# First experts of a gated two-layer model: alternating the two layers' products by chunk

## What was changed

TensorE goes by steps: step m does first-layer chunk m (of 72) and then second-layer chunk m - 5, and the search's totals, the choice, the tie ranks, the gate transposes and the bias products are put between steps. GpSimd makes low halves chunk by chunk, and low weights in two parts. Buffers are released by chunk instead of by slot; ScalarE splits an expert's weights after the second chunk of a slot and copies a slot's output out after the third of the next. In the search, two steps on VectorE become tensor_scalar with one tensor operand, the others being per-partition scalars. VectorE's list is the same work in nearly the same order. Instructions that only tracked copies which no slot made are gone.

```diff
-        CHUNKS = 2 * FC
-        total_at = [3 + 2 * CHUNKS * r // 3 for r in range(ROUNDS)]
-        choose_at = total_at[-1] + 5
-        turn_at = choose_at + 15
-        CHOOSE, TURN = choose_at // CHUNKS, turn_at // CHUNKS
+        CH, LAG = SLOTS * FC, 5
+        total_at = [5 + 8 * r // 3 for r in range(ROUNDS)]
+        choose_at = total_at[-1] + 2
+        rank_at, turn_at, bias_at = choose_at + 1, choose_at + 10, choose_at + 14
+        TURN = (turn_at - LAG) // FC
         GATE_STEPS = 14
-
-        def by_vector(n):
-
-            return ()
-
-        def highs(n, c):
-
-            return sum(k not in by_vector(m) for m in range(n + 1) for k in range(FC) if (m, k) <= (n, c))
-
-        def copies(n, c):
-            return FC * n + c + 1 - highs(n, c)
-
-        def need_high(eng, n, c):
-            need(eng, act_hi, highs(n, c))
-            need(eng, copied, copies(n, c))
-
-        def evacuated(n):
-            return GO <= n < LATE
+        EARLY_ADDS = [next(r for r in range(ROUNDS) if total_at[r] >= FC * (n + 1) + LAG) for n in range(GO)]
+
+        def weight_lows(q, part_):
+
+            return q + 1 if q < 2 else 2 * q - 1 + part_
...
-            def w1(n):
+            def w1(m):
+                n, c = divmod(m, FC)
                 q, b = part(n)
                 w = q % 2
-                if b == 0:
-                    pe.wait_ge(w_lo, q + 1)
-                if q == 0:
+                if b == 0 and c == 0:
+                    pe.wait_ge(w_lo, weight_lows(q, 0))
+                if q == 0 and c == 0:
                     pe.wait_ge(n_lo, b + 1)
-                for c in range(FC):
-                    need(pe, gelu_done, FC * (n - 1) + c + 1)
-                    if n == 0 and c == 2:
-                        pe.wait_ge(xt_out, GO)
-                    if n and c not in by_vector(n - 1):
-                        pe.wait_ge(act_hi, highs(n - 1, c))
-                    wc = slice(128 * c, 128 * c + 128)
-                    for k, (a, x) in enumerate(((WH, XH), (WL, XH), (WH, XL))):
-                        last = nc.tensor.matmul(P[:, c, :], a[:, w, wc], x[:, group(b)],
-                                                start=(k == 0), stop=(k == 2))
-                    last.then_inc(h_done, 1)
-                    between(CHUNKS * (n - 1) + c)
-
-            def w2(n):
+                if n == 0 and c == 2:
+                    pe.wait_ge(xt_out, GO)
+                need(pe, gelu_done, m - FC + 1)
+                need(pe, act_hi, m - FC + 1)
+                wc = slice(128 * c, 128 * c + 128)
+                for k, (a, x) in enumerate(((WH, XH), (WL, XH), (WH, XL))):
+                    last = nc.tensor.matmul(P[:, c, :], a[:, w, wc], x[:, group(b)],
+                                            start=(k == 0), stop=(k == 2))
+                last.then_inc(h_done, 1)
+
+            def w2(m):
+                n, c = divmod(m, FC)
                 q, b = part(n)
                 w, u = q % 2, n % 2
-                released(pe, n - 2)
-                for c in range(FC):
-                    need_high(pe, n, c)
-                    pe.wait_ge(low_done, 2 * n + 1 + c // 2)
-                    wc = slice(F0 + 128 * c, F0 + 128 * c + 128)
-                    for j in range(TPG):
-                        cols = slice(128 * j, 128 * j + 128)
-                        for k, (h, a) in enumerate(((HH, WH), (HH, WL), (HL, WH))):
-                            last = nc.tensor.matmul(BY[u][:, cols], h[:, u, c, cols], a[:, w, wc],
-                                                    start=(c == 0 and j == 0 and k == 0),
-                                                    stop=(c == FC - 1 and k == 2), skip_group_check=True)
-                    if c == FC - 1:
-                        last.then_inc(y_done, 1)
-                    between(CHUNKS * n + FC + c)
-
-            def between(chunk):
-                if chunk in total_at:
-                    total(total_at.index(chunk))
-                elif chunk == choose_at:
+                if c == 0:
+                    released(pe, n - 2)
+                    if b == 0:
+                        pe.wait_ge(w_lo, weight_lows(q, 1))
+                pe.wait_ge(act_hi, m + 1)
+                pe.wait_ge(low_done, m + 1)
+                wc = slice(F0 + 128 * c, F0 + 128 * c + 128)
+                for j in range(TPG):
+                    cols = slice(128 * j, 128 * j + 128)
+                    for k, (h, a) in enumerate(((HH, WH), (HH, WL), (HL, WH))):
+                        last = nc.tensor.matmul(BY[u][:, cols], h[:, u, c, cols], a[:, w, wc],
+                                                start=(c == 0 and j == 0 and k == 0),
+                                                stop=(c == FC - 1 and k == 2), skip_group_check=True)
+                last.then_inc(w2_done, 1)
+
+            def between(step):
+                if step in total_at:
+                    total(total_at.index(step))
+                elif step == choose_at:
                     choose()
-                elif chunk == turn_at:
+                elif step == rank_at:
+                    rank_ties()
+                elif step == turn_at:
                     turn_gates()
+                elif step == bias_at:
+                    gated_bias()
 
             def total(r):
                 pe.wait_ge(counted, 3 * r + 3)
@@ -765,6 +758,8 @@
                 pe.wait_ge(chosen, 2)
                 nc.tensor.matmul(BT[:, 0:1], W["ones"][:], cnt[:, 0:1], start=True, stop=True).then_inc(gate_products, 1)
                 nc.tensor.matmul(BC, W["ones"][:], on, start=True, stop=True).then_inc(gate_products, 1)
+
+            def rank_ties():
...
-            w1(0)
-            for n in range(SLOTS):
-                if n + 1 < SLOTS:
-                    w1(n + 1)
-                if n == TURN + 2:
-                    gated_bias()
-                w2(n)
+            for step in range(CH + LAG):
+                if step < CH:
+                    w1(step)
+                if step >= LAG:
+                    w2(step - LAG)
+                between(step)
...
-                need(act, y_done, GO * (q - 1))
+                need(act, w2_done, FC * GO * (q - 1))
                 nc.scalar.activation(WH[:, q % 2], WR[:, q % 3, 0:WC0], ACT.Copy).then_inc(w_hi, 1)
 
-            def gelus(n):
+            def gelu(m):
+                n, c = divmod(m, FC)
                 q, _ = part(n)
                 u = n % 2
-                for c in range(FC):
-                    bias = WR[:, q % 3, WC0 + c:WC0 + c + 1]
-                    act.wait_ge(h_done, FC * n + c + 1)
-                    if q == 0:
-                        act.wait_ge(n_lo, min(n + 1, GO))
-                    if c == 0:
-                        need(act, y_done, n - 1)
-                        need(act, low_done, 2 * (n - 1))
-                        need(act, copied, copies(n - 2, FC - 1) if n >= 2 else 0)
-                    nc.scalar.activation(HS[:, u, c, :], P[:, c, :], ACT.Gelu_apprx_tanh, bias=bias).then_inc(gelu_done, 1)
-                    if c not in by_vector(n):
-                        nc.scalar.activation(HH[:, u, c, :], P[:, c, :], ACT.Gelu_apprx_tanh, bias=bias).then_inc(act_hi, 1)
+                bias = WR[:, q % 3, WC0 + c:WC0 + c + 1]
+                act.wait_ge(h_done, m + 1)
+                if q == 0:
+                    act.wait_ge(n_lo, min(n + 1, GO))
+                need(act, low_done, m - 2 * FC + 1)
+                nc.scalar.activation(HS[:, u, c, :], P[:, c, :], ACT.Gelu_apprx_tanh, bias=bias).then_inc(gelu_done, 1)
+                need(act, w2_done, m - 2 * FC + 1)
+                nc.scalar.activation(HH[:, u, c, :], P[:, c, :], ACT.Gelu_apprx_tanh, bias=bias).then_inc(act_hi, 1)
 
             def output(n):
                 if evacuated(n):
-                    act.wait_ge(y_done, n + 1)
+                    act.wait_ge(w2_done, FC * (n + 1))
                     nc.scalar.activation(YS[:, n - GO].rearrange("p j d -> p (j d)"), BY[n % 2], ACT.Copy).then_inc(y_out, 1)
 
             for n in range(SLOTS):
                 q, b = part(n)
-                gelus(n)
-                output(n - 1)
-                if b == 0 and 2 <= q + 1 <= E0:
-                    high_weights(q + 1)
+                for c in range(FC):
+                    gelu(FC * n + c)
+                    if c == 1 and b == 0 and 2 <= q + 1 <= E0:
+                        high_weights(q + 1)
+                    if c == 2:
+                        output(n - 1)
...
-            def low_weights(q):
+            def low_weights(q, part_):
+                cols = slice(F0 * part_, F0 * part_ + F0)
                 pool.wait_ge(w_hi, q + 1)
-                nc.gpsimd.tensor_tensor(WL[:, q % 2], WR[:, q % 3, 0:WC0], WH[:, q % 2],
+                nc.gpsimd.tensor_tensor(WL[:, q % 2, cols], WR[:, q % 3, cols], WH[:, q % 2, cols],
                                         ALU.subtract).then_inc(w_lo, 1)
 
```

(73 more changed lines are left out.)

## What the kernel has to compute

```python
# 128 sequences of 64 tokens, width 128: T = 8192 tokens
x = x + tanh(g_xattn[0]) * attention0(layernorm(x), ctx)
x = x + tanh(g_ffn[0])   * ffn0(layernorm(x))       # the change acts here
x = x + tanh(g_xattn[1]) * attention1(layernorm(x), ctx)
x = x + tanh(g_ffn[1])   * ffn1(layernorm(x))

def ffn0(x):                       # 8 experts of 128 -> 512 -> 128, and a shared one
    logits = xf @ gate_weight.T
    scores = softmax(logits, axis=-1).T             # (8, T)
    vals, idx = top_k(scores.reshape(-1), 2 * T)    # the 2T best of all 8T scores
    gate = zeros((8, T)).at[idx // T, idx % T].add(vals)
    h = gelu(einsum('sd,edf->esf', xf, W1) + b1[:, None, :])
    y = einsum('esf,efd->esd', h, W2) + b2[:, None, :]
    out = einsum('es,esd->sd', gate, y)
    return out + gelu(xf @ Ws1 + bs1) @ Ws2 + bs2
```

## Where the time went without the edit

| what | us |
|---|---|
| time, median of 3 (lowest to highest) | 550.01 (548.09 to 554.64) |
| span of the profiled execution, slowest core | 548.7 |
| spans of the eight cores | 530.9 to 548.7 |
| mean granted clock of TensorE, by core | 0.903 to 0.917 |
| second-layer products (L745), first and last start | 293.2 and 412.6 |
| busy on TensorE from 285 to 414: search totals (L762), gate transposes (L776), bias products (L787, L789) | 5.4, 1.9, 3.9 and 3.9 |
| mean of one small step of the search (L948, L951, L957) | 0.159, 0.153, 0.148 |
| VectorE's wait for the bias products (L1024) | 10.7 |

### Its profile

One profiled execution on the slowest core, in us unless ns is written; L12 is line 12 of the kernel. 1 busy time (PEld: TensorE's weight loads), 2 busy tenths in 40 slices (PEclk: granted clock), 3 DMA queues, 4 the chain that ended last, 5 costly groups with the idle time before them and its releaser, 6 DMA issues. The chain is left out here.

```text
span 548.7 us, 15148 instructions; the slowest of 8 cores (530.9 to 548.7 us)
## 1 busy us (share of the span) xinstructions
PE 444.3 (81%) x5934; PEld 263.0 (48%) x5934; DVE 401.5 (73%) x877; ACT 336.3 (61%) x629; POOL 331.8 (60%) x318
## 2 busy tenths in 40 slices
PE   1548799998989989997668898987996766679975
PEld 1223455555555555554325666665865532324321
DVE  5725498888888888897467988887396069537896
ACT  3336487778778778864269888985571036235553
POOL 1214588887878767875237787877770008059862
PEclk9877699999999999998779999998797579679999
DMA  4264456665555656540001111110001100299500
GB/s 110 76 153 121 123 158 162 168 181 150 159 150 151 138 165 182 144 109 18 1 24 40 40 40 41 40 40 1 0 2 42 20 1 1 19 213 234 159 19 19
DMA packets 38490, 49.60 MB, mean 90 GB/s; under 512 B 6042, under 2 KB 27348, under 8 KB 38420
## 3 DMA queue, kind: packets, MB, share of 16 engines
q1 hardware_dynamic: 30964, 42.22, 28.7%
q10 hardware_dynamic: 7456, 6.43, 5.0%
HBM read 39.57 MB, written 9.05 MB: 89 GB/s over the span
## 5 line engine op out<-in xcount | busy, mean ns | idle before, releaser
L529 DVE TENSOR_REDUCE mx<-P 128x16 bf16<-128x1024 f32 x64 | 77.5, 1210 | 29.0 <-PE P L266 27.0
L887 POOL TENSOR_TENSOR HL<-HS,HH 128x1024 f16<-128x1024 f32 x36 | 81.0, 2256 | 26.1 <-ACT HH L853 24.9
L468 POOL TENSOR_TENSOR zh<-ES 128x512 f32<-128x512 f32 x64 | 81.6, 1276 | 12.0 <-ACT ES L403 11.7
L403 ACT ACTIVATE ES<-P 128x1024 f32<-128x1024 f32 x64 | 65.5, 1023 | 10.9 <-PE P L276 10.6
L1442 POOL TENSOR_TENSOR f_ac<-f_au,CB 128x512 f32<-128x512 f32 x32 | 46.1, 1464 | 26.4 <-DMA CB<-c_dram 20.0
L477 POOL TENSOR_TENSOR VV<-v,rz 128x256 f32<-128x256 f32 x64 | 39.8, 621 | 27.2 <-DVE rz L541 24.1
L851 ACT ACTIVATE HS<-P,WR 128x512 f32<-128x512 f32 x72 | 51.3, 712 | 6.8 <-PE P L729 6.4
L745 PE MATMUL P<-WH,HH 128*128 128x128 f16 x288 | 51.4, 223 | 2.0 <-POOL HL L887 1.3
L266 PE MATMUL P<-QM,KS 96*64 96x256 f16 x512 | 43.1, 292 | 12.2 <-DMA QM<-qk_scratch 8.6
L853 ACT ACTIVATE HH<-P,WR 128x512 f16<-128x512 f32 x72 | 51.7, 718 | 0.0
L745 PE MATMUL P<-WL,HH 128*128 128x128 f16 x288 | 51.4, 223 | 0.0
(11 more groups left out here) (343 smaller groups left out, 1351.0 us busy)
## 6 DMA issues: line engine op xcount, KB each, us to landing
qk_scratch<-qk SPq DMA_DIRECT2D x32, 256.0 KB, 4.0
CB<-c_dram SPq DMA_DIRECT2D x32, 256.0 KB, 8.2
QM<-qk_scratch SPq DMA_DIRECT2D x192, 32.0 KB
KS<-qk_scratch ACTq DMA_DIRECT2D x48, 128.0 KB
WR<-in_experts SPq DMA_DIRECT2D x9, 514.5 KB, 3.7
xg<-in_xT SPq DMA_DIRECT2D x16, 256.0 KB, 4.4
cg<-in_ctxT SPq DMA_DIRECT2D x16, 256.0 KB, 4.9
WR<-in_experts SPq DMA_DIRECT2D x8, 384.0 KB, 4.1
```

The source lines that it names most:

```text
L403: nc.scalar.activation(ES[:, n % ERING], s, ACT.Exp, scale=DH ** -0.5 / WSCALE ** 2).then_inc(exped, 1)
L468: nc.gpsimd.tensor_tensor(zh[:, n % ZRING], e[:, :, 0:L // 2], e[:, :, L // 2:L], ALU.add).then_inc(halved, 1)
L529: nc.vector.tensor_reduce(mx[:, n % 2], S[n % 2].rearrange("p u (h l) -> p (u h) l", l=L), AX.X, ALU.max).then_inc(maxed, 1)
L887: nc.gpsimd.tensor_tensor(HL[:, n % 2, hs], HS[:, n % 2, hs], HH[:, n % 2, hs], ALU.subtract).then_inc(low_done, 1)
```

## On the chip

The edit hardly moved the run time (+0.42%).

The changed kernel takes 552.4 us (median; 548.67 to 555.05) against 550.65 us for the kernel before. The ratio is 1.0042, with a 95% interval of 1.0024 to 1.0060, which is 2.3 us: the kernel became slightly slower, where 10 us less was forecast and 548 was the upper end of the range. (Executions disturbed in one die's clock are left out of all ratios, and of the median times of the experiments.)

A forecast was written before the change was run, and what follows sets the result against it. From 292 to 413 us the order of work, no engine alone, was the bound. A well-filled pipeline would take about 105 us instead of 121; about 10 of 15 us go, so 121 becomes 111 and 550 becomes 540 us, range 531 to 548.

The forecast's parts named there:

- about 10 of 15 us: Stage from 292 to 413 us: of 15 us that could go, about 10 do, so 121 us becomes 111.
- 5.8 us in which TensorE waited for the search's counts: In the search: its totals hold TensorE for 5.8 us, counted among what the stage loses now.
- 4.1 us in which it waited for the gates: At the gates: they hold TensorE for 4.1 us, counted among what the stage loses now.
- 5 us of lower clock: Around the gates and the bias: the granted clock fell to 0.83 and 0.66, worth 5 us.
- ScalarE's in-order wait: After an expert's second chunk: ScalarE waits for the old weights' last product, holding TensorE about 1 us for each of seven experts.
- The slower case that the prediction named: ScalarE's in-order waits stall every expert by over 2 us and the clock falls: 556 us; slower by over 1%, chance 0.07.
- the trial step's 1166 ns: In the search: the step waits out GpSimd's long subtraction; one tensor operand should save about 1 us in each of 15 rounds.
- the 1.3 us for a chunk: From 340 to 350 us TensorE issued 116 matmuls, 15 per hidden chunk: 1.3 us a chunk, 93 us for 72.
- Ten steps of room: Before the gate transposes: in the new order the gates get ten steps, some 13 us.
- VectorE as the end: At the stage's end: VectorE's additions still end it, so about 10 of the 15 us go.

## Review

### Why the prediction was wrong

**The step that failed, and the main cause.** The prediction's sum let about 10 of 15 us go: 5.8 us in which TensorE waited for the search's counts, 4.1 us in which it waited for the gates, and 5 us of lower clock. It priced nothing for what VectorE, GpSimd and ScalarE do to one another once TensorE no longer stands still. That step failed. The two waits went, but from the first product of the stage to the first product of the second layer's experts the kernel before takes 159.6 us and the changed one 161.5. What the new order gains is lost in two places. One is a burst of VectorE's additions that holds a GpSimd subtraction while TensorE needs its result: with the additions of 14 slots cut to one column the stage took 8.1 us less. The other is ScalarE's wait, in its fixed order of work, for old products: with its weight and output copies one or two chunks later (and GpSimd's weight parts with them) the stage took 7.2 us less. With both edits it took 13.0 us less, 148.5 us, and the kernel 537.5 us, a ratio of 0.9771 (0.9715 to 0.9827). This is near the forecast 540, but it is not the worth of the new order alone, as most of the additions' work is left out; the same cut in the old order gave 547.9 us (0.9971, 0.9936 to 1.0005). With all the work kept, the new order with the later copies took 543.4 us (0.9898, 0.9822 to 0.9975).

**The collision at the turn.** The turn is where the gates are transposed and come into use. When they are made, VectorE adds 20 stored outputs in a row, in 5.32 us. In the old order that burst began in a gap of GpSimd, as TensorE and ScalarE had been standing still for the gates, and held one subtraction for 2.8 us; cutting the additions to one column there gained 2.4 us of the stage. In the new order nobody waits for the gates, and the burst began 0.05 us after a subtraction of a low half did, which took 6.38 us instead of 1.16. Six of these took 11.93 us, TensorE waited 4.9 us, its granted clock fell to 0.66 over ten microseconds, and the bias products ran at the end of that stretch. Cutting the additions gained 8.1 us of the stage (542.5 us, ratio 0.9879, 0.9811 to 0.9948), and from the gates to the bias products the granted clock of core 7 then stayed at full. With all additions kept but spread in fours, the six subtractions took 7.95 us and TensorE ended 6.7 us earlier, so it is the burst and not the sum of VectorE's work that holds up TensorE there. The time of that kernel stayed at 549.7 us (ratio 1.0006), as the spread additions end later.

The Trainium skill, "SBUF — State Buffer", section "Who interferes with whom", says that VectorE and GpSimd share a pair of ports, that a VectorE instruction with two inputs in SBUF contends with a GpSimd instruction reading there, and that the one issued first holds the pair while the other is fully blocked. This trace agrees that they contend (a subtraction of 6.38 us beside the burst; 0.72 to 0.73 us for an addition where GpSimd is never idle, 0.27 in the burst). Which of them issued first it does not settle: on all eight cores the subtraction that was held is recorded as starting 0.04 to 0.05 us ahead of the burst. And it shows more than one instruction's wait, as the subtraction was held through 20 additions.

**The lower clock.** The sum counted 5 us for two stretches of ten microseconds in which 0.83 and 0.66 of the full clock were granted. None of this came back: in the changed kernel the same core was granted 0.66 from 370 to 380 us and 0.83 from 380 to 390. The first fell with TensorE's wait of 4.9 us for the low half.

**ScalarE's in-order wait.** The prediction had this right as a mechanism, a wait for the old weights' last product after the second chunk of an expert, and sized it at 1 us of TensorE for each of seven experts; these 7 us of new losses were not taken off in full in its sum, for 15 less 7 is 8 and not 10. In the search the size was near: TensorE waited about 1 us for ScalarE once in each expert (0.96 us at 324.7), though moving the copies later took only 0.45 us off an expert's period of 12.65. At the turn it was far off: ScalarE's wait was 13.6 us, as that product stood behind the delayed low half and the bias products, and GpSimd then stood 7.95 us for the weights. About half of it was the burst's doing, since it was 6.8 us with the additions cut. The slower case that the prediction named, over 2 us of stall in every expert, did not arise; one wait did the harm. Moving the copies, and GpSimd's weight parts with them, took the stage from 161.5 to 154.3 us and the kernel to 543.4 us. Part of these 7.2 us is that the burst now hit a weight half, not a low half; with the additions cut in both kernels the same move was worth 4.9 us.

**The search.** The prediction took the trial step's 1166 ns as waiting for GpSimd, which holds, and expected the form with one tensor operand to save about 1 us in each of 15 rounds. This form alone, put into the kernel before, left the median of the step at 1584 ns against 1569 and the kernel at 549.2 us (ratio 0.9976, 0.9939 to 1.0014); only with GpSimd's halved subtractions was it 480 ns. So what shorter rounds would have brought in the old order was not measured. In the changed kernel TensorE waited 0.6 us for counts and VectorE 15.5 us for TensorE's totals, so the rounds no longer set the pace there. The search ended 3.2 us earlier, with one chunk less of TensorE's work done by then, so some 1.6 us were won (an estimate: 3.2 less two half chunks of 0.8). Nor did the filled pipeline run at the 1.3 us for a chunk that the sum took from the old order's best stretch: an expert's eight chunks took 12.65 us in the search, 1.58 each. GpSimd's ten subtractions of an expert fill about 11.3 us of that (an estimate from six in 6.75 us and two weight parts of 1.12), so moving waits could have given back at most 1.3 us of an expert there.

**The gates.** Ten steps of room were enough: VectorE finished them 4.6 us before the transposes, and TensorE's wait of 4.1 us went. But that wait had been the gap in which half of the burst did no harm. The sum counted its removal as a gain and priced nothing for what it set off.

**VectorE as the end.** That its additions can end the stage was in the prediction, as a reason for taking 10 us and not 15, and two kernels show it: when TensorE got 12.3 us (later copies) or 6.7 us (spread additions) faster with full additions, 5.1 and 4.7 us came back behind its last product.

**The rest of the kernel.** Its code is unchanged, yet the second layer's experts, from their first to their last first-layer product, took 77.7 to 83.4 us on the cores of the kernel before and 76.8 to 88.1 on those of the changed one. On the longest core 0.81 was granted from 495 to 505 us, and on the other three of its die 0.78 to 0.81 from 485 to 515. This is not tied to the new order: the kernel before with only its search steps changed was granted 0.78 to 0.81 on four cores from 480 to 510 us. So a single core's end says little; the sum over the stage is the better measure.

### What to carry to other kernels

Before a stall is removed, look at which other engine does its heavy work in it: here a wait of 4 us for the gates also left GpSimd idle while half of a burst of VectorE's two-operand additions ran, and without it the whole burst fell on a subtraction that TensorE was waiting for. In a pipeline of four engines in order, put each wait for an older result where the result is already due, and where a collision cannot be avoided, let it hit work that is needed only later (here a weight half, 6.39 us instead of 1.16, for which TensorE did not wait). Judge such a change up to the point where the next stage starts, not up to the last product of one engine.

### What the runs showed of the hardware that was not expected

A single GpSimd subtraction of 512 columns, 1.16 us alone, took 6.38 us while VectorE ran 20 additions back to back: the additions ran at full speed, 0.27 us each, though the subtraction is recorded as starting 0.05 us before them. Where 36 additions met a GpSimd that had its next instruction always at hand, it was the other way about, 0.73 us for an addition and 1.1 to 1.2 us for a subtraction. What decides between the two is not shown. A step on three integers per partition waits for GpSimd with one tensor operand as it does with two (median 1584 and 1569 ns, and 480 ns where the subtractions were half as long).
